# A four-layer model on eight cores: TensorE's instruction order, three semaphore clears instead of eight, later gate turns

## The chip, the cores and the metric

One Trainium2 chip, one program on all 8 cores, each core with its own 2 of 16 sequences and no traffic between cores. The metric is the device time of the slowest core in microseconds; lower is better.

## The reference, cut to what matters

Four layers, each an attention-like block and a feed-forward block, each followed by a residual and a layer norm. Activations are 16 sequences x 256 tokens x 128 features, float32.

```python
x = _layernorm(x + _L0_attn_ref(x, ...))   # a0: per token, 16 heads attend to each other, head size 8, rope
x = _layernorm(x + _L0_ffn_ref(x, ...))    # f0: 8 experts 128->256->128, gelu; router is an MLP; top 2
x = _layernorm(x + _L1_attn_ref(x, ...))   # a1: 16 heads of 64 over 256 tokens, softmax
x = _layernorm(x + _L1_ffn_ref(x, ...))    # f1: 2 shared + 8 routed experts, 512 wide, rmsnorm, biases, sigmoid router
x = _layernorm(x + _L2_attn_ref(x, ...))   # m2: selective scan, state 16
x = _layernorm(x + _L2_ffn_ref(x, ...))    # f2: 1 shared + 8 routed experts, 512 wide, silu, top 2 of logits
x = _layernorm(x + _L3_attn_ref(x, ...))   # a3: window of 3 keys, 16 heads of 8
x = _layernorm(x + _L3_ffn_ref(x, ...))    # f3: gate/up/down with 352 columns, blocks of 16 rounded to fp4

def fp4_quant_dequant(x):                  # used on f3's input and on its hidden values
    scale = max(abs(block)) / 6
    return _GRID[searchsorted(_MID, abs(x / scale))] * sign(x) * scale
```

## The kernel before, in words

The kernel is written engine by engine: each stage has one hand-ordered program for each of TensorE (PE), VectorE (DVE), ScalarE (ACT), GpSimd (POOL) and the DMA queue SP. Each engine runs its program in order, and semaphores are the only links between them. Eight stages follow one another, called through `run` (L234): a0, f0, a1, f1, m2, f2, a3, f3. A stage's setup for a later stage (weights split into a high and a low part) runs inside an earlier one through `ahead`.

`run` puts the five programs into a block (L244). The block ends with a drain of each engine and a barrier over all of them. Behind it `run` clears the stage's semaphores on POOL (L265) and goes through a second barrier (L266). This happens after each of the eight stages.

A core holds 512 tokens as two sequences, s = 0 and 1, of 256 tokens each. Exact float32 products are made of three passes (`mm3`, L60): high x high, low x high, high x low. `Tail` ends a stage: residual (L88) plus result on PE, statistics and normalisation on DVE, the power on POOL, and the turned copy for the next stage on PE, ACT and DVE. `keep_running(bank, n)` (L272) issues n matmuls of zeros, 256 columns each, whose result nobody reads; we call them keepers.

**a0.** DVE multiplies queries and keys for each of four 128-token tiles n = 0..3 (`qk_products`), PE sums the products of tiles 0, 1 and 3 (`sum_scores`, L533), DVE takes the maximum and subtracts it (`shift`, L632), ACT takes the exponential, DVE multiplies with the values (`pv_products`), PE or DVE sums them, DVE divides (`normalise`), and `project(s)` brings both tiles of a sequence through the output weights.

**The mixtures f0, f1, f2** (`mixture`) go over NU = experts x ht pieces k of 128 hidden columns (ht 2 in f0, 4 in f1 and f2; NU 16, 40, 36). PE's step k is: `hidden(k)` (three passes into one of four banks), `gates_turned` if k == GT, `gate(r)` for the routed expert r that is due, `outward(k - 3)`. ACT applies the activation (L900), DVE or ACT copies the rounded high part (L1154, L909), DVE subtracts it for the low part (L1163), and for k == GT DVE makes the low part of the turned gates (`low_gates`, L1100) after its low part of piece k. `gate(0)` waits for `low_gates`. ACT's and DVE's loops use the same schedule:

```python
GT = 4 if router == "mlp" else 2
def gate_at(r): return max((n_shared + r) * ht, GT + 1 + r)
def gated_at(r): return min(max((n_shared + r + 1) * ht - 1 + LAG, gate_at(r)), NU - 1)
```

`gated(r)` on DVE multiplies expert r's output with its gate; its output lies in one of two banks, so that the first piece of expert r + 2 waits for it (f0: `outward(4)` waits for `gated(0)`). f1 also has a root-mean-square norm: PE turns it, ACT makes two scaled high parts RH (L895), DVE two low parts RL (L1127), one each for shared and routed experts.

**a3** ends with the products of the output weights (L2114) after the residual and a bias row. **f3** codes x of both sequences on DVE (`code`, L154 to L176), PE multiplies with gate and up weights (`gate_up`, L2272), ACT takes silu, DVE multiplies (`h`, L2325), DVE codes h of both sequences (704 columns each), PE turns the codes (L2291) and multiplies with the down weights (L2297).

## Time and profile before

| what | value |
|---|---|
| time, median of 2 runs | 530.52 us (527.37 to 533.68) |
| the profiled execution's own time | 524.68 us |
| its span, slowest core | 522.9 us |
| spans of the other cores | 518.6 to 522.9 us |
| PE busy | 440.2 us, 84% |
| DVE busy | 399.4 us, 76% |
| ACT, POOL busy | 46%, 41% |
| mean granted TensorE clock | 0.91 to 0.93 by core |

The stages end at about 55, 101, 220, 299, 388, 457, 482 and 522 us of the span. The time outside the span is 1.8 us. A granted clock of 1.00 is 2.4 GHz, 0.50 is 1.2 GHz.

### The profile page before, as it was taken

Reading aid. Unit: us, or ns where it says so; the run is one execution under the profiler, and the core shown is the slowest. Engines: PE = TensorE matmul, PEld = TensorE weight load, DVE = VectorE, ACT = ScalarE, POOL = GpSimd, SP = SyncE. Lnnn points to the kernel's source line nnn. Section 1 sums busy time; section 2 is a strip of 40 time slices with the busy share of each in tenths; the row PEclk is TensorE's granted clock in tenths of the full one; section 3 lists DMA queues with packets and bytes.
Section 4 is the critical chain, followed back from the end, with each engine's and each line's share of the span. In section 5 each row is a group of like instructions: output and inputs, shape, how many; then the busy total and the mean of one; then the engine's idle time right before and its main releaser. Section 6 shows DMA issues by size and latency. Waiting matters only on the chain. (4 is left out here: it accounts for less than half of the span.)

```text
span 522.9 us, 6881 instructions; the slowest of 8 cores (518.6 to 522.9 us)
## 1 busy us (share of the span) xinstructions
PE 440.2 (84%) x2298; PEld 322.0 (62%) x2298; DVE 399.4 (76%) x785; ACT 239.1 (46%) x420; POOL 212.7 (41%) x198
## 2 busy tenths in 40 slices
PE   7978879878999999889999863988778999965674
PEld 5856546666889998767777721222256777754363
DVE  5796577665988875388888668999868888666695
ACT  2340736025443544357776358555416776240320
POOL 2782115323534540404663341777711565222131
PEclk9787979996999999979999975899999999997698
DMA  6900300050000000026220040000003220000000
GB/s 173 292 10 2 80 1 1 20 153 0 1 1 1 3 1 21 0 82 147 96 92 2 1 142 0 0 2 0 1 13 108 81 67 0 1 1 0 2 0 20
DMA packets 10875, 21.14 MB, mean 40 GB/s; under 512 B 3060, under 2 KB 5720, under 8 KB 10776
## 3 DMA queue, kind: packets, MB, share of 16 engines
q1 hardware_dynamic: 10376, 18.72, 12.0%
q0 software_dynamic: 320, 1.84, 1.5%
q8 instruction: 18, 0.29, 0.2%
q10 hardware_dynamic: 144, 0.15, 0.1%
q14 instruction: 17, 0.14, 0.1%
HBM read 20.44 MB, written 0.26 MB: 40 GB/s over the span
## 5 line engine op out<-in xcount | busy, mean ns | idle before, releaser
L1163 DVE TENSOR_TENSOR f_hl<-bank,f_hh 128x512 fp32r<-128x512 f32 x92 | 63.1, 689 | 3.6 <-ACT f_hh L909 1.2
L854 POOL TENSOR_TENSOR f_w_l<-f_w_in,f_w_h 128x1024 fp32r<-128x1024 f32 (+1 forms) x19 | 41.2, 2167 | 48.9 <-ACT f_w_h L880 48.9
L1154 DVE CAST f_hh<-bank 128x512 fp32r<-128x512 f32 x69 | 47.6, 690 | 12.0 <-ACT bank L900 6.8
L272 PE MATMUL bank<-still 128*128 128x256 bf16 x358 | 49.2, 297 | 3.2 <-PEq L266 2.1
L1813 POOL TENSOR_TENSOR m_hc<-m_h,m_cs 128x512 f32<-128x512 f32 x32 | 40.6, 1270 | 24.5 <-DVE m_h L1971 24.5
L867 POOL TENSOR_TENSOR f_acc<-f_acc,f_tmp 128x512 f32<-128x512 f32 x20 | 25.9, 1293 | 56.6 <-DVE f_tmp L1115 56.6
L1895 PE MATMUL bank<-m_hc,idF 128*128 128x512 f32 x64 | 37.3, 671 | 9.9 <-POOL m_hc L1813 9.8
L272 PEld LDWEIGHTS bank<-still 128*128 128x128 bf16 x358 | 37.4, 106 | 11.7 <-issue 3.5
L1355 POOL TENSOR_TENSOR a_up_in<-a_up_in 128x256 f32<-128x256 f32 x32 | 24.0, 762 | 50.2 <-DVE a_up_in L1648 49.9
L900 ACT ACTIVATE bank<-bank 128x512 f32<-128x512 f32 x52 | 30.3, 584 | 24.2 <-PE bank L64 24.1
L62 PE MATMUL bank<-f_hh,f_w_h 128*128 128x512 f32 x92 | 40.7, 442 | 0.0
L1971 DVE TENSOR_TENSOR_SCAN m_h<-bank,m_dbu 128x512 f32<-128x512 f32 x32 | 38.8, 1216 | 0.0
L64 PE MATMUL bank<-f_hl,f_w_h 128*128 128x512 f32 x92 | 36.6, 397 | 0.0
L63 PE MATMUL bank<-f_hh,f_w_l 128*128 128x512 f32 x92 | 36.3, 394 | 0.0
L900 ACT ACTIVATE bank<-bank,f_b 128x512 f32<-128x512 f32 x40 | 26.4, 659 | 16.2 <-PE bank L64 15.2
L1851 ACT ACTIVATE bank<-m_delta,m_a 128x510 f32<-128x510 f32 x32 | 22.1, 690 | 23.4 <-DVE m_h L1971 23.2
L1537 PE MATMUL bank<-a_va,a_pt 128*128 128x65 f32 x256 | 30.9, 275 | 0.0
L1537 PEld LDWEIGHTS bank<-a_va,a_pt 128*128 128x128 f32 x256 | 29.8, 192 | 0.9
L1387 ACT ACTIVATE a_pt<-bank 128x512 f32<-128x512 f32 x32 | 18.7, 595 | 24.8 <-PE bank L1522 24.8
L1895 PEld LDWEIGHTS bank<-m_hc,idF 128*128 128x128 f32 x64 | 10.1, 195 | 30.3 <-POOL m_hc L1813 29.8
L1659 DVE TENSOR_REDUCE a_negm<-bank 128x2 f32<-128x512 f32 x32 | 22.1, 690 | 7.0 <-PE bank L1496 6.5
L1648 DVE TENSOR_TENSOR a_up_in<-bank,a_cs 128x512 f32<-128x512 f32 x32 | 21.3, 687 | 6.9 <-PE bank L1470 6.7
(391 smaller groups left out, 1148.0 us busy)
## 6 DMA issues: line engine op xcount, KB each, us to landing
f_w_in<-in_f_w SPq DMA_DIRECT2D x19, 512.0 KB, 5.1
a_up_in<-in_a_up SPq DMA_DIRECT2D x5, 512.0 KB, 5.6
f_w_in<-in_f_w SPq DMA_DIRECT2D x8, 256.0 KB, 5.2
m_sel<-in_m_sel POOLq DMA_DIRECT2D x1, 1024.0 KB, 11.6
f_sel<-in_f_sel POOLq DMA_DIRECT2D x3, 256.0 KB, 6.7
a_fw_in<-in_f_w SPq DMA_DIRECT2D x1, 576.0 KB, 5.5
a_cs<-in_a_cs SPq DMA_DIRECT2D x2, 256.0 KB, 7.2
a_wout<-in_a_wout SPq DMA_DIRECT2D x1, 512.0 KB, 9.8
```

Source lines behind the costliest of these rows:

```text
L62: nc.tensor.matmul(out, wh, xh, start=start, stop=False)
L63: nc.tensor.matmul(out, wl, xh, start=False, stop=False)
L64: return nc.tensor.matmul(out, wh, xl, start=False, stop=stop)
L272: self.nc.tensor.matmul(bank[:, 0:T], self.still[:, 0:P], self.still[:], start=True, stop=True)
L854: pool.tensor_tensor(w_l[:, e % WR, :], w_in[:, e % RAW, :], w_h[:, e % WR, :].bitcast(F32), ALU.subtract).then_inc(w_low, 1)
L900: act.activation(hidden, hidden, act_fn, bias=b1[:, k:k + 1] if biases else 0.0).then_inc(h_act, 1)
L1154: v.tensor_copy(hh[:, k % HR, :], hidden).then_inc(h_high, 1)
L1163: v.tensor_tensor(hl[:, k % HR, :], hidden, hh[:, k % HR, :].bitcast(F32), ALU.subtract).then_inc(h_split, 1)
L1537: m = nc.tensor.matmul(out, pt[:, n % NP, k * T + t * P:k * T + (t + 1) * P], va[:, k, h, :], start=(k == 0), stop=(k == KC - 1))
L1813: pool.tensor_tensor(hc[:, q % RC, :], h[:, q % RH, :], cs[:, n % 2, :], ALU.mult).then_inc(hc_done, 1)
L1895: nc.tensor.matmul(ps[bY[k]][:], self.idF[:], hc[:, q % RC, :], start=(n == 0), stop=(n == NST - 1)).then_inc(sum_done, 1)
L1971: v.tensor_tensor_scan(h[:, q % RH, :], dA[q % RA], dbu[:, q % RD, :], 0.0, ALU.mult, ALU.add).then_inc(h_done, 1)
```

## The change

`run` takes an argument `clear`; only f0, m2 and f3 clear the semaphores and pass the second barrier. In a0 the biases and the rope tables get a semaphore each, `queries(1)` and the values' products go ahead of other PE work, twelve keepers before `sum_scores(0)` go, the residual goes ahead of the last tile's division, `project(1)` goes ahead of the first tail's turn, and DVE's `pv_products(3)` goes ahead of the first tail's statistics. In the mixtures GT grows by two, f0 has pieces 0, 1 and 3 rounded by ACT also, and in f1 RL 0 is made ahead of the second choice, RL 1 after piece 1, with PE's waits split to match. a1 has 32 keepers for 44 in its head, 11 for 8, and six more at c = 1 and c = 2. a3 has residual and bias ahead of the 14 keepers and 30 keepers at its end. f3 starts with 30 keepers, does all of sequence 0 first on PE and ACT, and DVE's h of sequence 1 is made inside the coding of sequence 0, behind L161.

```diff
-    def dve_scaled(self, link, N):
+    def dve_scaled(self, link, N, between=idle):
...
         link(v.tensor_tensor(self.blocks(v_), self.blocks(self.ab[:, 0:N]), self.wide(self.rsc, N), ALU.mult))
+        between(v)
...
             a0_room.close()
-            self.run(f0())
+            self.run(f0(), clear=True)
...
             f2_setup, f2 = self.mixture(f2_room, "logits", ACT.Silu, 1, 4, high_by="vector")
-            self.run(m2(), f2_setup)
+            self.run(m2(), f2_setup, clear=True)
...
             a3_room.close()
-            self.run(f3())
+            self.run(f3(), clear=True)
...
-    def run(self, main, *setups):
+    def run(self, main, *setups, clear=False):
...
-        nc.clear_and_free_semaphores(self.group_sems)
-        nc.all_engine_barrier()
-        self.group_sems = []
+        if clear:
+            nc.clear_and_free_semaphores(self.group_sems)
+            nc.all_engine_barrier()
+            self.group_sems = []
...
         vec, cs = sb("vec", [P, 6]), sb("cs", [P, 2 * T])
-        w_loaded, up_loaded, tables_loaded, loaded = (sem("weights_loaded"), sem("raising_loaded"), sem("tables_loaded"),
-                                                      sem("constants_loaded"))
+        w_loaded, up_loaded, vec_loaded, cs_loaded, loaded = (sem("weights_loaded"), sem("raising_loaded"), sem("biases_loaded"),
+                                                              sem("tables_loaded"), sem("constants_loaded"))
...
             sp.dma_start(up_in[:], I["a0_up"]).then_inc(up_loaded, 16)
-            for dst, src in ((vec, "a0_vec"), (cs, "a0_cs")):
-                sp.dma_start(dst[:], I[src]).then_inc(tables_loaded, 16)
+            sp.dma_start(vec[:], I["a0_vec"]).then_inc(vec_loaded, 16)
+            sp.dma_start(cs[:], I["a0_cs"]).then_inc(cs_loaded, 16)
...
-        TABLES, LOADED = 16 * 2, 16 * 3
+        LOADED = 16 * 3
...
                 load.scalar(act)
-                act.wait_ge(tables_loaded, TABLES)
+                act.wait_ge(vec_loaded, 16)
...
                 def project(s):
+                    if s == 0:
+                        pe.wait_ge(self.x_loaded, 32)
+                        pe.wait_ge(loaded, LOADED)
+                    pe.wait_ge(on_done[s], 1)
+                    tail[s].pe_residual()
...
                     m.then_inc(ont_ps[s], 1)
-                    if s == 0:
-                        pe.wait_ge(self.x_loaded, 32)
-                        pe.wait_ge(loaded, LOADED)
-                    tail[s].pe_residual()
...
                 queries(0)
+                queries(1)
...
                 keys(0)
-                queries(1)
                 keys(1)
+                for s in range(S):
+                    raised(s, 2, bB[s][:, T:2 * T]).then_inc(v_ps[s], 1)
...
                 turn_tokens(1)
-                for s in range(S):
-                    raised(s, 2, bB[s][:, T:2 * T]).then_inc(v_ps[s], 1)
-                self.keep_running(vtok_bank, 12)
...
                 blend(2)
-                self.keep_running(bA[0], 14)
+                self.keep_running(bA[0], 18)
+                project(1)
                 tail[0].pe(pe)
-                project(1)
-                self.keep_running(bA[0], 16)
+                self.keep_running(bA[0], 20)
                 tail[1].pe(pe)
-                self.keep_running(bA[0], 6)
+                self.keep_running(bA[0], 9)
...
                 link = Chain(dve, dchain)
-                dve.wait_ge(tables_loaded, TABLES)
+                dve.wait_ge(vec_loaded, 16)
...
+                dve.wait_ge(cs_loaded, 16)
...
                 pv_products(2)
+                pv_products(3)
                 tail[0].dve_stats(dve, link)
-                pv_products(3)
...
         LAG = 3
-        GT = 4 if router == "mlp" else 2
+        GT = 6 if router == "mlp" else 4
...
-                return k % 4 == 2
+                return k % 4 == 2 or small and k < 4
...
                     for g in range(2):
+                        if g:
+                            act.wait_ge(rl_done, 1)
...
                         if rms and e in (0, n_shared):
-                            pe.wait_ge(rl_done, 1 if e == 0 else 2)
+                            pe.wait_ge(rh_done, 1 if e == 0 else 2)
...
                     xh, xl = x_parts(e)
-                    mm3(nc, ps[bH[k % HP]][:], w_h[:, e % WR, s], w_l[:, e % WR, s], xh, xl).then_inc(h_ps, 1)
+                    out, high, low = ps[bH[k % HP]][:], w_h[:, e % WR, s], w_l[:, e % WR, s]
+                    nc.tensor.matmul(out, high, xh, start=True, stop=False)
+                    nc.tensor.matmul(out, low, xh, start=False, stop=False)
+                    if rms and j == 0 and e in (0, n_shared):
+                        pe.wait_ge(rl_done, 1 if e == 0 else 2)
+                    nc.tensor.matmul(out, high, xl, start=False, stop=True).then_inc(h_ps, 1)
...
                     if not rms:
-                        self.keep_running(ps[bR if router == "mlp" else bG], 16 if router == "mlp" else 10)
+                        self.keep_running(ps[bR if router == "mlp" else bG], 12 if router == "mlp" else 6)
...
                 if rms:
-                    self.keep_running(ps[bO[1]], 5)
+                    self.keep_running(ps[bO[1]], 20)
...
                     m.then_inc(rnt_ps, 1)
-                    self.keep_running(ps[bO[1]], 10)
+                    self.keep_running(ps[bO[1]], 5)
...
                 def rms_low(g):
-                    dve.wait_ge(rh_done, 2)
+                    dve.wait_ge(rh_done, g + 1)
...
                     choose_first()
+                if rms:
+                    rms_low(0)
+                if router != "mlp":
...
                 if rms:
-                    rms_low(0)
                     set_gates()
-                    rms_low(1)
...
                                     ALU.subtract).then_inc(h_split, 1)
+                    if rms and k == 1:
+                        rms_low(1)
...
                 issued = {"values": 0, "turns": 0}
-                self.keep_running(ps[bMISC], 44)
+                self.keep_running(ps[bMISC], 32)
...
                 m.then_inc(xnt_ps, 1)
-                self.keep_running(ps[bMISC], 8)
+                self.keep_running(ps[bMISC], 11)
...
                             project(c, r)
+                    if c in (1, 2):
+                        self.keep_running(ps[bST[0]], 6)
...
                 ahead(pe)
+                for s in range(S):
+                    pe.wait_ge(v_kept[s], 1)
+                    tail[s].pe_residual()
+                    nc.tensor.matmul(tail[s].out_ps, one_row[:], bo[:], start=False, stop=False)
...
                 for s in range(S):
-                    tail[s].pe_residual()
-                    nc.tensor.matmul(tail[s].out_ps, one_row[:], bo[:], start=False, stop=False)
-                for s in range(S):
...
                     mm.then_inc(tail[s].y_ps, 1)
+                self.keep_running(bC[0], 30)
...
                 input_turned(0)
-                silu(0, 0)
+                for t in range(KC):
+                    silu(0, t)
                 input_turned(1)
-                silu(0, 1)
-                for t in range(KC):
-                    silu(1, t)
-                for s in range(S):
+
+                def h_sign(s):
...
                     fp4[s].act_sign(act, h[s][:], NH, sign_done[s])
+
+                h_sign(0)
+                for t in range(KC):
+                    silu(1, t)
+                h_sign(1)
...
+                self.keep_running(bank[0][0], 30)
                 turn_input(0)
-                gate_up(0, 0)
+                for t in range(KC):
+                    gate_up(0, t)
                 turn_input(1)
-                gate_up(0, 1)
...
                     pe.wait_ge(h_done[s], 1)
-                    self.keep_running(bank[s][3], (55, 16)[s])
+                    tail[s].pe_residual()
+                    self.keep_running(bank[s][3], (50, 20)[s])
...
                     m.then_inc(hqt_ps[s], 1)
-                    tail[s].pe_residual()
...
-                def code(s, src, N, n):
+                def code(s, src, N, n, between=idle):
...
                     dve.wait_ge(sign_done[s], 2 * n - 1)
-                    fp4[s].dve_scaled(link, N)
+                    fp4[s].dve_scaled(link, N, between)
...
                     fp4[s].dve_rounded(xq[s][:].rearrange("p c d -> p (c d)"), NX).then_inc(q_done[s], 1)
-                for s in range(S):
+                def gated(s):
...
                     m.then_inc(h_done[s], 1)
+
+                def second(v):
+                    gated(1)
+
+                gated(0)
...
                     dve.wait_ge(h_done[s], 1)
-                    code(s, h[s][:], NH, 2)
+                    code(s, h[s][:], NH, 2, (second, idle)[s])
...
                 for s in range(S):

```

## Rows read from the trace of the kernel before

**Rows 1.** The page, part 1: busy time, share of the span, instructions.

```profile
PE 440.2 (84%) x2298; PEld 322.0 (62%) x2298; DVE 399.4 (76%) x785; ACT 239.1 (46%) x420; POOL 212.7 (41%) x198
```

**Rows 2.** Spans and mean granted TensorE clock of the cores, core 4.

```profile
core 4: 522.9 us, clock 0.913
```

**Rows 3.** Lines 244, 265, 266 at two borders: durations ns, first and last start us.

```profile
L244 PEldq EVENT_SEMAPHORE  x1: 51/51/51, 55.4 to 55.4; - x1
...
L265 POOLq EVENT_SEMAPHORE_RANGE_CLEAR  x1: 463/463/463, 55.6 to 55.6; - x1
...
L266 PEldq EVENT_SEMAPHORE  x1: 51/51/51, 56.3 to 56.3; - x1
...
L244 PEldq EVENT_SEMAPHORE  x1: 51/51/51, 220.4 to 220.4; - x1
...
L266 PEldq EVENT_SEMAPHORE  x1: 51/51/51, 221.1 to 221.1; - x1
```

**Rows 4.** Timeline, first stage: start us, us, engine, line, operation [idle before <-releaser].

```profile
6.67 0.82 ACT L449 ACTIVATE a_lat_h<-bank,a_vec 32x256 fp32r<-32x256 f32 x2 [1.74 <-DMA a_cs<-in_a_cs]
...
15.03 2.74 PE L272 MATMUL bank<-still 128*128 128x256 bf16 x12
...
25.93 0.42 DVE L632 TENSOR_REDUCE a_mx<-bank 128x16 f32<-128x256 f32 x1 [3.01 <-PE bank L533]
...
40.55 0.49 DVE L282 BATCH_NORM_STATS2 a_stats<-bank 128x6 f32<-128x128 f32 x2 [1.32 <-PE bank L557]
...
51.26 0.50 DVE L282 BATCH_NORM_STATS2 a_stats<-bank 128x6 f32<-128x128 f32 x2 [2.96 <-PE bank L557]
```

**Rows 5.** Timeline of f0, the first mixture.

```profile
68.89 1.06 PE L963 MATMUL bank<-idF,f_G 128*64 128x128 f32 x4 [3.95 <-DVE f_G L1095]
...
82.32 0.39 PE L62 MATMUL bank<-XH,f_w_h 128*128 128x512 f32 x1
...
84.34 0.39 PE L62 MATMUL bank<-XH,f_w_h 128*128 128x512 f32 x1
...
85.74 0.39 PE L62 MATMUL bank<-XH,f_w_h 128*128 128x512 f32 x1
```

**Rows 6.** Timeline, head of a1.

```profile
104.80 1.12 DVE L1625 TENSOR_SCALAR a_pt<-X,a_mv,a_rs 128x128 f32<-128x128 f32 x4 [1.12 <-POOL a_rs L1344]
...
106.98 0.60 PE L1449 MATMUL bank<-idF,a_pt 128*128 128x128 f32 x4
```

**Rows 7.** Stretch of a1: busy us by engine, then granted clock, DMA.

```profile
118.00:126.00 8.00, 6.43 (x25) 5.23 (x24) 3.13 (x6) 3.44 (x8) 2.32 (x3) 0.51 0.00 0
```

**Rows 8.** Timeline, head of f1.

```profile
228.53 0.79 PE L62 MATMUL bank<-f_RH,f_w_h 128*128 128x512 f32 x1
...
230.22 0.66 ACT L900 ACTIVATE bank<-bank,f_b 128x512 f32<-128x512 f32 x1 [1.31 <-PE bank L64]
```

**Rows 9.** Timeline, head of f2.

```profile
399.35 0.50 PE L974 MATMUL bank<-f_gst,f_sel 64*128 64x512 f32 x1
...
401.28 0.39 PE L62 MATMUL bank<-f_hh,f_w_h 128*128 128x512 f32 x1
...
401.36 0.69 DVE L1163 TENSOR_TENSOR f_hl<-bank,f_hh 128x512 fp32r<-128x512 f32 x1
```

**Rows 10.** Timeline, end of a3.

```profile
475.09 0.75 DVE L2153 TENSOR_TENSOR a_on<-a_o,bank 128x256 f32<-128x256 f32 x2
...
478.17 1.16 PE L2114 MATMUL bank<-a_wo,a_on 128*128 128x128 f32 x8
```

**Rows 11.** Timeline of f3, the last stage.

```profile
490.95 0.43 DVE L176 SCALAR_TENSOR_TENSOR f_xq<-f_code,f_signscale 128x256 f32<-128x256 f32 x1
...
497.04 0.53 DVE L2325 TENSOR_TENSOR f_h<-bank,f_silu 128x352 f32<-128x352 f32 x1 [0.66 <-ACT f_silu L2245]
...
500.00 1.59 DVE L162 TENSOR_SCALAR f_upper<-f_scaled 128x704 f32<-128x704 f32 x1
...
501.62 0.53 DVE L166 TENSOR_SCALAR f_code<-f_scaled 128x704 f32<-128x704 f32 x1
```

## The prediction

> **What bounds the kernel now.** The table of busy shares comes first: TensorE (PE) is busy 84% of the span [rows 1], but a share over eight stages says little. The spans of the cores show that the slowest core has a mean granted clock of 0.913 [rows 2]. As the two levels are 1.00 and 0.50, that is (1 - 0.913) x 2 x 522.9 = 91 us at 1.2 GHz. So PE's busy time holds idle matmuls and slow ones. Then I read the timeline of each stage's head and end, and looked for the wait that ends last. The long middles of a1, f1, m2 and f2 are untouched by the change, and I cost them at nothing. What is left are five borders, the choice of experts at the heads of the mixtures, all of a0, the end of a3, and f3, where DVE sets the time: its coding chain has no holes except where h is made.
>
> I sum against the profiled execution, 522.9 us of span and 524.7 us of time. The median of the two runs shown, 530.5, is 1.1% above it; a gain of some 20 us is nearly the same number on both.
>
> **Borders.** Line 244's barrier opens at 55.4 and line 266's at 56.3: 0.9 us for clear and second barrier; at 220.4 and 221.1 it is 0.7 [rows 3]. All engines wait there, so it lies on the path. Five borders lose it (behind a0, a1, f1, f2, a3), 5 x 0.8 = 4.0 us. The block's own drain and barrier stay. The three clears left take more semaphores each; a clear lasted 0.46 [rows 3], so I allow 0.2 for them: **-3.8**, from -3.3 to -4.5.
>
> **a0.** Four steps, all on DVE's chain. (1) ACT's high latents waited 1.74 us for the rope table, which only DVE's rope needs; PE's latents were ready some 0.4 us before 6.67 [rows 4]. -0.4; queries(1) fills PE meanwhile. (2) Twelve keepers at 15.03 took 2.74 us, 0.23 each, at half clock [rows 4], while tile 0's products were already made. PE's sums therefore came late, and DVE waited 3.01 us for tile 1's [rows 4]. Without the keepers the sums start when the products are there. DVE's own work up to that point then ends last, save half a microsecond: -2.5. If PE stays slow longer for want of the keepers, only -1.2. (3) DVE waited 1.32 us for project(0) at 40.55 [rows 4]; with pv_products(3) ahead of it there is work instead: -1.3. pv_products(3) needs its exponential, which ACT makes much earlier. (4) At the end DVE waited 2.96 us for project(1) [rows 4]. Residual and first turn go out of that chain; the transposes, ACT's copy and the output product stay: -1.2, bounds -0.8 and -1.5. The tail's POOL step moves behind POOL's setup work, which has ended by then; its cover is DVE's normalise. Sum **-5.4**, bounds -3.7 and -6.0.
>
> **f0.** PE stood 3.95 us before the gates' turn, until DVE's choice was made [rows 5]. With GT = 6, two more steps come first: hidden(5), hidden(6), outward(1), outward(2). A step without a gate takes 85.74 - 84.34 = 1.40 [rows 5], so 2.8 us of the hole are filled. A step with a gate takes 84.34 - 82.32 = 2.02 [rows 5]; there are still eight of them. But gated(0) moves from DVE's k = 5 to 7, and outward(4), in step 7 too, waits for it: an activation (0.66 [rows 8]), a gate copy of about the same, a product of 0.69 [rows 9], minus what PE still has to do. That new hole costs about 1.0. Three copies moved from DVE to ACT shorten DVE's way to the choice by less than one copy, as hl waits for ACT instead; what they free is cover. **-1.8**, bounds -3.5 (the clock stays up) and +1.0 (the second hole is full size and the twelve keepers delay the turn).
>
> **a1.** The head's normalised x was ready at 104.80 + 1.12 = 105.92, but 44 keepers held PE until 106.98 [rows 6]. With 32 the transposes wait for DVE instead: -1.05. The keepers at c = 1 and 2 stand ahead of a maximum. In 118 to 126 us PE was granted 0.51 and busy 6.43 us [rows 7]. If the twelve keep it fast, half of that comes back, of which waits hide most; if they don't, they cost 12 x 0.23 = 2.7 at half clock [rows 4], partly in waits. I take -0.4, bounds -3 and +1.5. Sum **-1.4**.
>
> **f1.** PE's first product began at 228.53, after RL 0, which stood behind the whole choice; ACT's first activation began at 230.22 after a wait of 1.31 for PE [rows 8]. With RL 0 ahead of the second choice PE is done before ACT has made RH 1 (which now waits for RL 0) and loaded gelu's table. So the wait of 1.31 goes, and ACT starts about 1.1 earlier. RL 1 now stands behind piece 1 on DVE, one more pass of about 0.7, ahead of the low parts of pieces 2 and 3; PE sits on step 3 at that time and has turned gates to do. **-1.2**, bounds -2.0 and +1.0.
>
> **f2** is the one place where the change should hurt. gate(0) started at 399.35, right behind low_gates, which DVE made after the low part of piece 2. With GT = 4 it comes after the low part of piece 4, which lies at 401.36 [rows 9] and starts 0.7 earlier without low_gates in front: low_gates ends about 402.0. PE's step 5 holds gate(0), so outward(2), at 401.28 before [rows 9], starts near 402.4. From there PE sets the stage's pace. The keepers saved and the hole at 395 filled are worth nothing as DVE's chain ends later. **+1.2**, bounds -0.3 and +3.0 (half clock after that hole).
>
> **a3.** DVE had divided both sequences at 475.84, yet PE began the output product at 478.17, as residual and bias stood between [rows 10]. Moved up, they lie in a stretch in which PE waits for the exponential: that wait is their cover; if it were gone they would cost their 2.3 us again. The 30 keepers at the end last 3.4 us at full clock (0.11 each, half of 0.23), DVE's tail about as long: at most +0.2. **-2.3**, bounds -1.5 and -3.0.
>
> **f3.** DVE ended the second coding at 490.95 + 0.43 = 491.38, and h was complete only at 497.04 + 0.53 = 497.57 [rows 11]: 6.2 us with 4 x 0.53 of own work, 4.1 idle. PE at half clock and the order (0,0), input 1, (0,1) made it so. With sequence 0 done first, both of its h parts follow at 491.4; the first coding step starts, sequence 1's h goes in behind L161, ACT's silu(1,0) and (1,1) being due at about that time. L162 then starts about 4.1 us earlier than 500.00. It took 1.59 us beside POOL's signed scale, L166 with the same columns 0.53 [rows 11]; 1.05 us of h work now lie between, so POOL is done: -1.0 for one of the two. The shared port is what the Trainium skill describes (SBUF — State Buffer, SBUF: two separate sides): an exclusive lock for the whole instruction, the loser blocked. By that rule L162 starts clean only if POOL's instruction has ended; the trace agrees (1.59 against 0.53). Against this I set 0.5 for PE at half clock in the last product, as 20 keepers leave a longer hole there. **-4.6**, bounds -3.0 and -6.0.
>
> **Sum.** -3.8 - 5.4 - 1.8 - 1.4 - 1.2 + 1.2 - 2.3 - 4.6 = -19.3: 505.4 on the profiled execution, 511.2 on the median. I take **510**.
>
> TensorE's idle time is where the Trainium skill (TensorE: Matmul & The Clock Gate, What's actually happening) speaks against parts of this: "the default state is throttled, and activity releases the throttle". Fewer keepers in a0, f0, f2 would by that rule leave slow stretches; that is the third rival.
>
> **Rivals.** (A) The waits come back in another place: in a0 the sums at half clock replace the keepers (-1.2 for -2.5) and project(1) gains nothing, in f0 the hole moves to outward(4) whole (0), in f1 RL 1 delays DVE (0), in f3 ACT's sign of sequence 0, now ahead of silu 1, makes h late (-2.5). Then -3.8 - 2.9 + 0 - 1.0 + 0 + 1.5 - 2.0 - 2.5 = -10.7, time 519. For it: each place has a queue in which one more wait is enough. Against: the terms of rows 3, 4, 10 and 11 are waits for work that simply moves out.
>
> (B) The clock stays up where keepers were added: of the 91 us at half clock some 16 more go, in a1, a3 and f3, and with PE on the path in a third of them it is worth 3 to 5 more: 506.
>
> (C) Slower than before. Half clock in new holes: a0 without its twelve keepers, f0 in 64 to 68, f1 after step 3, f2 at 395 and 400, f3's end. The longest spell shown covers all of 118 to 126 [rows 7]. A spell of 8 us busy costs 4 us where PE is on the path; six give 24, against a gain of 19: about 535. It decides from some 40 us more at half clock. Against it: the added keepers, and the long mixtures run at 1.00 once started.
>
> (D) The clears cost nothing in fact, as the block's barrier waits for a drain in any case, and the engines' next programs start no earlier: 515. Against it: nothing but POOL's clear lies between the two barriers.
>
> **How the numbers follow.** Forecast, -15 to -24: 0.60. A: 0.22. B: 0.06. C: 0.04. D: 0.08. Faster by over 2% (which is about what a measurement of this kernel can tell from no change) needs under 519.9: the forecast, B, D and half of A, 0.85. Within 2%: the rest of A, 0.12. Slower 0.03. The range takes in A and B and the step from the profiled execution to the median: 500 to 521.
>
> **What would show it.** Right: line 266 only three times; stages a0 and f3 shorter by 5 each without the border, a3 by 2; DVE's wait before the second L632 pair gone; L162 once at about 0.55; in f2 gate(0) later than before. Wrong: granted clock of 0.5 in stretches of a0, f0 or f1 that had 1.0; L162 starting less than 3 us earlier; a hole before outward(4) in f0 over 2 us.

## The result and the profile after

The changed kernel took 515.97 us in the median (515.41 to 525.24, 11 runs), the kernel before 527.75 us on the same chip: ratio 0.9788, 95% interval 0.977 to 0.9806. That is 11.2 us or 2.1% faster. The interval reaches 0.9806: the kernel is faster, but that the gain is over 2% is not settled. I had forecast 510 in a range of 500 to 521, that is -19.3 us on the profiled execution. The time lies in the range, but of the forecast gain only 58% came, and between the two profiled executions 9.7 us, one half. Some luck is in the closeness to 510: over ten runs the kernel before took 527.75 us, 2.8 less than the 530.52 that I had added from. The profiles of e5 (cores 0 to 3) and e8 (cores 2 to 7) are of disturbed executions, with a granted clock of 0.81 over most of f1 and m2, so their totals are not used.

The page of the changed kernel, parts 1, 2 and 5: TensorE's busy time, its granted clock over 40 slices in tenths, and the group of the idle matmuls (the keepers), line 274 now.

```profile
PE 443.1 (86%) x2361; PEld 323.4 (63%) x2361; DVE 395.0 (77%) x782; ACT 240.9 (47%) x423; POOL 212.1 (41%) x198
...
PEclk9798989898999999999999965999997899997998
...
L274 PE MATMUL bank<-still 128*128 128x256 bf16 x421 | 55.8, 291 | 3.5 <-PEq L268 2.1
```

Beside [rows 1], PE is busy for 3 us more in a span 9 us shorter: there are more idle matmuls. The spans of its cores, two of the eight:

```profile
core 4: 512.8 us, clock 0.935
core 5: 513.8 us, clock 0.934
```

Core 4 stood at 522.9 us and 0.913 [rows 2]. So (1 - 0.935) x 2 x 512.8 = 67 us are still at 1.2 GHz, 24 fewer than the 91 of before.

An eight-stage kernel is compared stage by stage. All engines meet in a barrier at a stage's end, so the moment at which the block's barrier opens (line 244, now 245) cuts every core's span into eight. Here are the medians of the eight cores, from one profiled execution of each kernel. "Own" is the difference without the border's part, which is read from the time between that barrier and the first work behind it. The two last columns are the time spent at half clock; one stretch at half clock is called a spell below.

| stage | before | changed | own | forecast | half clock before | changed |
|---|---|---|---|---|---|---|
| a0 | 54.7 | 50.9 | -3.8 | -5.4 | 13.7 | 13.7 |
| f0 | 45.7 | 44.1 | -0.7 | -1.8 | 6.8 | 3.4 |
| a1 | 118.1 | 117.9 | -0.3 | -1.4 | 5.1 | 5.1 |
| f1 | 78.4 | 77.3 | -0.3 | -1.2 | 6.8 | 0.0 |
| m2 | 89.0 | 88.6 | +0.3 | 0 | 23.9 | 25.6 |
| f2 | 69.4 | 72.8 | +2.7 | +1.2 | 3.4 | 6.8 |
| a3 | 24.9 | 23.1 | -0.8 | -2.3 | 6.8 | 5.1 |
| f3 | 39.7 | 34.8 | -4.1 | -4.6 | 15.1 | 6.9 |
| borders | | | -2.7 | -3.8 | | |
| sum | | | -9.7 | -19.3 | | |

In this pair every sign I forecast is right (m2's zero apart), and every stage came out worse than forecast. One profile is one draw, though: in a second one of the changed kernel (e12) the own differences, against the same profile of before, are -3.1, -0.7, +0.3, -0.3, +0.3, +1.2, -0.4 and -4.9, with the borders -10.3. So a1's sign is not certain, and f3 gained more than forecast there. Where the two profiles differ, the spells differ: f2 took 72.8 us with 6.8 at half clock and 71.4 with 3.4.

**Borders.** Where the clear is gone, the first work starts 0.05 us behind the barrier, and it started 0.78 to 1.03 behind it before: 0.94, 0.79, 0.73, 0.97 and 0.74 saved, 4.2 in all. The clears that are left eat a third of that. Lines 267 and 268 of the changed kernel, core 4 (durations ns min/median/max, first and last start us):

```profile
L267 POOLq EVENT_SEMAPHORE_RANGE_CLEAR  x3: 681/737/871, 96.9 to 511.8; - x3
...
L268 PEldq EVENT_SEMAPHORE  x3: 51/51/51, 97.8 to 512.7; - x3
```

A clear took 0.46 in [rows 3]; these take 0.68 to 0.87, with a longer drain ahead. a1 starts 0.08 later behind its border, f2 0.75 later, and the end behind the last barrier is 1.28 where it was 0.64. Net -2.7.

**The stages** in the timeline of core 4 (start us, duration us; ahead of the arrow the idle time before the instruction, behind it what ended it), in the order a0, f0, f1, f2, a3, f3:

```profile
14.03 6.59 PE L535 MATMUL bank<-a_prod,idF 128*128 128x256 f32 x16 [1.08 <-DVE a_prod L616]
...
24.54 0.42 DVE L634 TENSOR_REDUCE a_mx<-bank 128x16 f32<-128x256 f32 x1 [2.14 <-PE bank L535]
...
44.25 2.13 PE L274 MATMUL bank<-still 128*128 128x256 bf16 x18
46.21 0.60 PE L88 MATMUL bank<-X,idF 128*128 128x256 f32 x2
...
48.33 0.50 DVE L284 BATCH_NORM_STATS2 a_stats<-bank 128x6 f32<-128x128 f32 x2 [2.49 <-PE bank L560]
...
60.87 0.51 PE L62 MATMUL bank<-f_hh,f_w_h 128*128 128x512 f32 x1 [1.32 <-DVE f_hl L1174]
...
63.05 0.50 PE L62 MATMUL bank<-f_hh,f_w_h 128*128 128x512 f32 x1 [0.52 <-DVE f_hl L1174]
...
68.47 0.49 PE L984 MATMUL bank<-f_gst,f_sel 64*128 64x512 f32 x1 [0.59 <-DVE f_gst L1110]
70.47 0.47 PE L62 MATMUL bank<-f_hh,f_w_h 128*128 128x512 f32 x1 [1.50 <-DVE f_acc L1125]
...
223.53 1.82 ACT L905 ACTIVATE bank<-bank,f_b 128x512 f32<-128x512 f32 x3
...
395.38 0.79 PE L984 MATMUL bank<-f_gst,f_sel 64*128 64x512 f32 x1 [2.18 <-DVE f_gst L1110]
...
470.28 1.98 PE L2130 MATMUL bank<-a_wo,a_on 128*128 128x128 f32 x8 [1.25 <-DVE a_on L2170]
...
472.05 4.32 PE L274 MATMUL bank<-still 128*128 128x256 bf16 x30
...
474.12 0.73 DVE L98 TENSOR_SCALAR X<-bank,a_meanvar,a_rstd 128x128 f32<-128x128 f32 x2 [0.16 <-POOL a_rstd L109]
...
489.36 0.52 DVE L163 TENSOR_SCALAR f_upper<-f_scaled 128x704 f32<-128x704 f32 x1
...
504.08 2.53 PE L2319 MATMUL bank<-f_wd,f_hqt 128*128 128x128 f32 x12 [0.96 <-ACT f_hqt L2281]
```

a0: the wait before DVE's second pair fell from 3.01 [rows 4] to 2.14 and is not gone. The sums start with the products, at 14.03 and not 17.57, but the first sixteen take 6.59 us, nearly all of it at half clock. The waits of 1.32 and 2.96 [rows 4] became 0 and 2.49; in front of that last one stand 18 idle matmuls that end 1 us after DVE's last piece is there.

f0: the hole of 3.95 [rows 5] became four, 1.32 + 0.52 + 0.59 + 1.50 = 3.93. The first gate product starts 15.8 us after the stage's first matmul (52.64), and started 16.0 after it before.

f2: the first gate product comes 12.95 us after the stage's first matmul, and came 10.32 after it before (399.35 in [rows 9], whose first matmul started at 389.03).

a3: the output product started 19.5 us after the stage's first matmul before (478.17 in [rows 10], first matmul at 458.64) and starts 16.5 after it now (first matmul at 453.79), 3.0 earlier. But the thirty idle matmuls behind it take 4.32 us and end at 476.4, 1.5 after DVE's last pass. They took the gain back.

f3: the first bounded pass of 704 columns (L162, now L163) comes 12.7 us after the stage's first work (476.67) and took 0.52; it came 16.6 after it before (500.00, first work at 483.39) and took 1.59 [rows 11]. The last product takes 2.53 at half clock where it took 1.60.

a1, core 5, where keepers lie. Before, and then changed:

```profile
101.70 6.63 PE L272 MATMUL bank<-still 128*128 128x256 bf16 x44 [2.02 <-PEq L266]
108.17 0.60 PE L1449 MATMUL bank<-idF,a_pt 128*128 128x128 f32 x4
...
120.14 0.50 PE L1496 MATMUL bank<-a_KH,a_QH 64*128 64x256 f32 x2
```

```profile
97.50 5.32 PE L274 MATMUL bank<-still 128*128 128x256 bf16 x32 [2.13 <-PEq L268]
102.65 0.60 PE L1462 MATMUL bank<-idF,a_pt 128*128 128x128 f32 x4
...
114.53 0.83 PE L274 MATMUL bank<-still 128*128 128x256 bf16 x6
115.29 0.50 PE L1509 MATMUL bank<-a_KH,a_QH 64*128 64x256 f32 x2
```

From the first idle matmul to the transposes it is 6.47 before and 5.15 now: the head gives 1.32 on a core with a spell there, and 1.0 on one at full clock (4.80 and 3.79). But four cores have that spell now, and two had it before. To the second pair of scores it is 18.44 and 17.79: the second six have taken 0.65 of it back. And the half clock of [rows 7] comes all the same.

### The profile page after: what moved, and what is told of

Read it like the earlier page. It is cut to its first block and busy times, and to the rows that moved or that the text cites. A ratio compares the mean times of both kernels' runs of the same rounds, so it can differ in the third digit from the quotient of the medians.

```text
span 513.8 us, 6946 instructions; the slowest of 8 cores (507.8 to 513.8 us)
## 1 busy us (share of the span) xinstructions
PE 443.1 (86%) x2361; PEld 323.4 (63%) x2361; DVE 395.0 (77%) x782; ACT 240.9 (47%) x423; POOL 212.1 (41%) x198
## 3 DMA queue, kind: packets, MB, share of 16 engines
q0 software_dynamic: 320, 1.84, 1.7%
## 5 line engine op out<-in xcount | busy, mean ns | idle before, releaser
L274 PE MATMUL bank<-still 128*128 128x256 bf16 x421 | 55.8, 291 | 3.5 <-PEq L268 2.1
L1165 DVE CAST f_hh<-bank 128x512 fp32r<-128x512 f32 x66 | 45.5, 690 | 14.4 <-ACT bank L905 10.0
L274 PEld LDWEIGHTS bank<-still 128*128 128x128 bf16 x421 | 43.3, 105 | 12.4 <-issue 3.8
L62 PE MATMUL bank<-f_hh,f_w_h 128*128 128x512 f32 x92 | 41.8, 454 | 5.8 <-DVE f_hl L1174 4.3
L1400 ACT ACTIVATE a_pt<-bank 128x512 f32<-128x512 f32 x32 | 18.7, 594 | 23.9 <-PE bank L1535 23.9
L62 PEld LDWEIGHTS bank<-f_hh,f_w_h 128*128 128x128 f32 x92 | 17.7, 193 | 17.1 <-DVE f_hl L1174 7.6
```

The source lines that it names most:

```text
L62: nc.tensor.matmul(out, wh, xh, start=start, stop=False)
L274: self.nc.tensor.matmul(bank[:, 0:T], self.still[:, 0:P], self.still[:], start=True, stop=True)
L1165: v.tensor_copy(hh[:, k % HR, :], hidden).then_inc(h_high, 1)
```

## The experiments

All times are medians; "stage" numbers are medians of the cores from barrier to barrier, as in the table. Comparisons were made in three groups of four kernels, e1 to e4, e5 to e8, e9 to e12. In these groups the kernel before took 532 to 535 us, more than in the first comparison (see e12); so the kernels are compared with the changed kernel's 515.97 and, in e12, 515.73 us, and ratios to the kernel before are given only for completeness.

**e1: clears behind every stage again.**

```diff
-    def run(self, main, *setups, clear=False):
+    def run(self, main, *setups, clear=True):
```

> The changed kernel with the clear and the second barrier behind every stage again. In the changed kernel's trace the first matmul of a stage starts 0.06 us after the block's barrier where the clear is gone, and 0.73 to 0.97 us in the kernel before; but 1.26 and 1.53 us where a clear was kept, and 1.4 us pass behind the last one. Theory 1 (what a clear costs grows with the semaphores it takes, so that three big ones give back part of the gain): this run is 2.7 us above the changed kernel, some 518.7, with the five heads at 0.73 to 0.97 again and the ends of f0, m2 and f3 shorter by 0.1, 0.75 and 0.7. Theory 2 (the work behind a border starts no earlier for it, rival D): no difference, within 0.5 us, and the stages themselves shorter by what the heads get longer.

517.19 us (a fourth execution took 549.55), ratio 0.970 (0.9656 to 0.9744): 1.5 above the changed kernel of e12. The first matmuls stand 0.99, 0.84, 0.79 and 1.03 behind the barrier again, and 0.79 in f3. The clears on core 4:

```profile
L267 POOLq EVENT_SEMAPHORE_RANGE_CLEAR  x8: 222/304/464, 50.9 to 512.3; - x8
```

Theory 1 as to the borders: eight clears of 0.22 to 0.46 against three of 0.68 to 0.87, 2.7 us by the heads. The total shows 1.2 less; the stages between moved too: f1 got 3.4 us of half clock (79.3), f0 (43.5) and f2 (70.6) lost as much. Rival D falls.

**e2: f2's gates turned at unit 2.**

```diff
-        GT = 6 if router == "mlp" else 4
+        GT = {"mlp": 6, "sigmoid": 4, "logits": 2}[router]
-   self.keep_running(..., 12 if router == "mlp" else 6)
+   self.keep_running(..., 12 if router == "mlp" else 10)
```

> The changed kernel with the third mixture f2 alone turning its gates at unit 2 again, with ten keepers. Theory 1 (the late turn makes gate(0) late and PE slow): f2 shorter by 2.7 us in the median of the cores (72.8 to some 70.1 from barrier to barrier), first gate product 10.3 us after the stage's first matmul and not 12.9, the half clock of 3.4 us behind it gone, total 513.3. Theory 2 (f2 is longer for another reason, as the split of the three matmuls, or what m2 leaves behind): f2 shorter by under 1 us and total 515 to 516.

514.71 us, ratio 0.9654 (0.9628 to 0.9679). f2 took 70.1 on all eight cores, 2.7 less than 72.8. First matmul and first gate product, timeline of core 4:

```profile
382.58 0.24 PE L62 MATMUL bank<-f_wrh,XH 128*128 128x8 f32 x1 [1.77 <-PEq L268]
...
392.88 0.50 PE L984 MATMUL bank<-f_gst,f_sel 64*128 64x512 f32 x1
```

10.3 us, as before the change. Theory 1. Against cores of the changed kernel with the same 3.4 us at half clock (71.4) it is 1.3 less; the rest is the spell that went. The total fell by less: in this execution a0 (52.2), a3 (24.1) and f3 (35.8) took 1.0 to 1.3 more, and a1 (118.6) 0.7, with the same code.

**e3: turns back in f0 and f1, halfway in f2.** 

```diff
-        GT = 6 if router == "mlp" else 4
+        GT = {"mlp": 4, "sigmoid": 2, "logits": 3}[router]
-   self.keep_running(..., 12 if router == "mlp" else 6)
+   self.keep_running(..., 16 if router == "mlp" else 6)
```

> The changed kernel with the turn at unit 4 and sixteen keepers again in f0, at unit 2 in f1, and at unit 3 (between old and new) in f2; ACT's three extra copies stay. Theory 1 (in f0 the hole of 3.95 us at the turn was only spread over four holes of 1.32, 0.52, 0.59 and 1.50, as DVE's choice and its low parts end last either way): f0 longer by under 1 us, 44.1 to 44.1 to 45.0, with one hole of 3 to 4 us again. Theory 2 (the two more steps did fill 2 us of it): f0 longer by 1.5 to 2. In f1 the first gate is used only at step 8: 77.3 within 0.2. In f2 the low part of the gates stands one piece earlier on DVE: 1.3 us of the 2.7 come back, and if the half clock goes too, all of it. Total 515 to 516 by theory 1, 516 to 517 by theory 2.

515.68 us, ratio 0.9674 (0.9641 to 0.9706). f0 took 42.8, 1.3 **less** than with the late turn: neither theory. Core 1, f0:

```profile
62.49 1.06 PE L973 MATMUL bank<-idF,f_G 128*64 128x128 f32 x4 [2.59 <-DVE f_G L1105]
...
65.86 0.49 PE L984 MATMUL bank<-f_gst,f_sel 64*128 64x512 f32 x1
```

The hole at the turn is 2.59, not 3.95, and the first gate product is 14.6 us after the first matmul, 1.2 to 1.4 earlier than in either kernel. f1: 77.4, unchanged. f2: the first gate product came 1.3 earlier, as expected, but the stage took 73.0: all eight cores have a spell of 3.4 us some 14 us into the stage, which five had in the changed kernel. Only the full step of e2 is without it on all.

**e4: four groups of idle matmuls resized.** 

```diff
-                self.keep_running(bA[0], 18)
+                self.keep_running(bA[0], 8)
-                    if c in (1, 2):
+                    if c == 1:
-                self.keep_running(bC[0], 30)
+                self.keep_running(bC[0], 16)
-                    self.keep_running(bank[s][3], (50, 20)[s])
+                    self.keep_running(bank[s][3], (50, 36)[s])
```

> The changed kernel with four groups of idle matmuls resized, each in a stage of its own: 18 to 8 ahead of the second projection in a0, the six at c = 2 in a1 out, 30 to 16 behind a3's last product, 20 to 36 ahead of f3's last transposes. Theory 1 (three of them hold PE at work that was ready, the fourth lets the clock fall): a0 shorter by 0.8 (the residual started 1.0 us after its input was there), a1 by 0.65, a3 by 1.4 (they end 1.5 us behind DVE's last pass), f3 by 0.9 (its last product took 2.53 us at half clock and 1.60 before): total 512.2. Theory 2 (without them the clock falls where they stood, and the work behind them takes as much longer): each of a0, a1 and a3 unchanged within 0.3 with 3.4 us more at half clock, f3 unchanged as the hole stays: total 515 to 516.

510.55 us, ratio 0.9578 (0.9533 to 0.9623), 5 us below the changed kernel. The waits are as theory 1 has them. Core 4, a0 and f3:

```profile
44.59 1.04 PE L274 MATMUL bank<-still 128*128 128x256 bf16 x8
...
47.58 0.50 DVE L284 BATCH_NORM_STATS2 a_stats<-bank 128x6 f32<-128x128 f32 x2 [1.40 <-PE bank L560]
...
499.17 1.60 PE L2319 MATMUL bank<-f_wd,f_hqt 128*128 128x128 f32 x12 [0.96 <-ACT f_hqt L2281]
```

The wait of 2.49 is 1.40. a3 took 21.7 (-1.4) and f3 34.0 on all cores, where it had spread from 33.9 to 35.3. In a1, cores with the same time at half clock are 0.4 to 0.7 faster (116.8 for 117.2, 117.9 for 118.6). a0 as a whole is not shorter, 51.4 for 50.9: the stretch from the third maximum to the last statistics is (22.9 for 23.5), but the third maximum came at 24.4 and not 23.6, with the same code ahead of it. These are some 3 of the 5 us. The rest shows as missing spells on five cores, in f0 (42.6), whose code is the same, and in a1 (115.5); that the resizing sent them away is not shown.

**e5: a0's twelve keepers, f0's turn and copies, f1's head as before.**

```diff
+                self.keep_running(vtok_bank, 12)
                 sum_scores(0)
-                return k % 4 == 2 or small and k < 4
+                return k % 4 == 2
```

with GT = 4 and 16 keepers, and f1's lines of the diff undone.

> The changed kernel with three places as they were, each in a stage of its own: a0's twelve idle matmuls ahead of the sums; all of f0's turn (unit 4, sixteen keepers) and without ACT's three extra copies; f1's head (both low parts of the normalised x behind the whole choice, five and ten keepers). a0: theory 1 (the twelve cost as much PE time as they save in clock, so their removal was worth little): a0 within 0.5 us of the changed kernel's median of 50.9, and fewer cores with a spell of half clock between 11 and 20 us; theory 2 (their removal was worth the forecast 2.5 us): 53 or more. f0: it was 42.8 with the turn at 4 and ACT's copies kept; if the copies matter 43.3 to 43.8, if not 42.8. f1: theory 1 (the new order gains 0.8 at the first activation and loses most of it again by the end): 77.6; theory 2 (all of it was lost in half clock at the head, which the keepers remove): 78.5 and more, with a spell at f1's head. Total near 515 by theories 1, 518 by theories 2.

Its total, 524.23, is not used. a0: 50.8, with the twelve back, against 50.9 (and 50.9 to 52.2 in the five profiles that have the changed kernel's a0): their removal was worth nothing. Four cores had 6.8 to 10.2 us at half clock in a0 and took 49.2 to 50.6, the four with 13.7 took 51.0 to 52.0. Between 10 and 24 us four cores have at most 3.4 us at half clock, and none to two in those five profiles: the twelve may hold the clock on some cores and give PE's time for it. f0: 45.3. f1 on cores 4 to 7: 78.1, with 6.8 us at half clock at its head.

**e6: the joined kernel.** e4's diff, and:

```diff
-        GT = 6 if router == "mlp" else 4
+        GT = {"mlp": 4, "sigmoid": 4, "logits": 2}[router]
-   self.keep_running(..., 12 if router == "mlp" else 6)
+   self.keep_running(..., 16 if router == "mlp" else 10)
```

> The changed kernel with what the runs so far point to: the four groups of idle matmuls resized, the turn at unit 4 with sixteen keepers in f0, at unit 2 with ten in f2. Theory 1 (stages add up): the resized run's 510.6 less 2.7 in f2 (73.2 to 70.1 there) and less 0 to 1.3 in f0 (its fast spell was in part there already): 506.5 to 507.5. Theory 2 (what one stage wins, the clock takes in the next, since the spells move): 509 to 511.

507.94 us, ratio 0.9528 (0.9469 to 0.9586): a0 50.6, f0 42.8, a1 116.7, f2 70.1, a3 21.9, f3 34.0. The total is half a microsecond above theory 1: the gains add up.

**e7: the hole in a0 filled, the last six of a1 out.**

```diff
                 blend(0)
+                self.keep_running(bB[1], 22)
                 project(0)
-                    if c == 1:
-                        self.keep_running(ps[bST[0]], 6)
```

> The joined kernel with 22 idle matmuls in a0 between the first blend and the first projection, where PE stood still for 2.91 us, and without the last six in a1. Theory 1 (this hole makes the spell of half clock at 36 to 43 us): the spell is gone or halved on most cores, the second blend takes 4 us and not 6.7, and the wait for the second projection falls; a0 0.5 to 1 us shorter, 50 to 50.5 in the median. Theory 2 (the spell has another cause): it stays, and the 22 hold the projection up where they run at half clock: a0 the same or longer. a1 without the six: as long as with them, 115.5 to 118 with the number of spells as before, or 1.4 longer for each spell more.

509.18 us. In a0 the spell at 36 to 43 us is gone on all eight cores, and DVE's two statistics of the tail stand 3.64 us apart on all (3.6 to 4.2 in e6), but half of the cores now have a spell at the stage's end, and a0 is not shorter (51.3). In a1 four cores took 121.2 with 17 us at half clock. Cores 0 and 3 over a1 (window, then busy us of PE, PEld, DVE, ACT, POOL, then granted clock):

```profile
93.00:216.00 123.00, 112.98 (x913) 100.89 (x914) 85.58 (x195) 49.80 (x107) 48.62 (x62) 0.93 0.09 24
...
93.00:216.00 123.00, 111.56 (x938) 99.66 (x937) 88.06 (x207) 49.85 (x107) 50.31 (x64) 0.99 0.10 30
```

**e8: f3's order alone, in the kernel before.** The kernel before with

```diff
                 turn_input(0)
-                gate_up(0, 0)
+                for t in range(KC):
+                    gate_up(0, t)
                 turn_input(1)
-                gate_up(0, 1)
...
+                gated(0)
                 for s in range(S):
                     dve.wait_ge(h_done[s], 1)
-                    code(s, h[s][:], NH, 2)
+                    code(s, h[s][:], NH, 2, (second, idle)[s])
```

and ACT's order of the diff, but no keepers, and the residual where it was.

> The kernel before with nothing changed but f3's order: sequence 0's four products, its activations and h first, sign and scale of it next, sequence 1's h behind the scaling. No keepers are added, and the sums residual stays where it was. Theory 1 (the order is the gain): the bounded pass of 704 columns starts 3.0 to 3.9 us earlier than 16.6 us after the stage's first work and takes 0.53 the first time; f3 39.7 to 35.5 to 36. Theory 2 (the thirty keepers at the stage's head are the gain, as the products run at half clock without them): the pass starts under 2.5 us earlier, f3 37 or more.

f3 took 37.4 to 38.1 us on seven cores, 1.6 to 2.3 less than 39.7, and 39.0 on core 7. Core 0, a product, the bounded pass and the last product:

```profile
493.95 1.38 PE L2277 MATMUL bank<-f_wg,f_xqt 128*128 128x352 f32 x2
...
501.02 0.71 DVE L163 TENSOR_SCALAR f_upper<-f_scaled 128x704 f32<-128x704 f32 x1
...
516.57 2.07 PE L2302 MATMUL bank<-f_wd,f_hqt 128*128 128x128 f32 x12
```

The bounded pass comes 14.1 to 14.8 us after the stage's first work, 1.8 to 2.5 earlier than 16.6; in the changed kernel it comes 3.9 earlier. Theory 2: the products run at half clock (1.38 where they take 0.76 behind the thirty keepers), and about half of the gain is the keepers'. The last product took 2.07, as the hole ahead of it grew.

**e9: both together, and fewer in a0's tail.** To e6:

```diff
                 blend(0)
+                self.keep_running(bB[1], 22)
...
-                self.keep_running(bA[0], 20)
+                self.keep_running(bA[0], 14)
-                self.keep_running(bA[0], 9)
+                self.keep_running(bA[0], 6)
```

> The joined kernel with the 22 idle matmuls between a0's first blend and first projection, this time with a1's first six kept, and with fewer idle matmuls in a0's tail (20 to 14, 9 to 6). Theory 1 (the six at c = 1 keep a1 from the spell of 17 us that four cores of the run without them had; the 22 are harmless): no core above 118 in a1, a0 at 50.0 to 50.5, total 506 to 508. Theory 2 (the 22 in a0 shift the moments at which the clock is set, and this sent a1 into the long spell): again cores with 17 us at half clock and 121 us in a1, total 509 or more.

506.97 us, ratio 0.9549 (0.9429 to 0.9668), the lowest of all; no core above 117.9 in a1. a0 is 51.0, not the 50.0 to 50.5 of theory 1.

**e10: the joined kernel without the last six in a1.**

```diff
-                    if c == 1:
-                        self.keep_running(ps[bST[0]], 6)
```

> The joined kernel without the last six idle matmuls in a1 (those at c = 1), and nothing else. Theory 1 (the six matter): some or most cores have a spell of 10 us or more in a1 and 120 us or more there, total 509 to 511. Theory 2 (they don't; the long spell came of a0's 22): a1 at 115.5 to 118 on all cores, total 508 within 1.

510.35 us. Four cores had 10.2 us at half clock in a1 and took 119.4, the others 116.6 to 117.9; no core had 17. So the six are worth some 2 us in the median here (118.6 for 116.7), but the long spell of e7 did not come without the 22. Neither theory alone, as far as one profile of each can tell.

**e11: three single parts undone in the joined kernel.** ACT's extra copies; f1's head; in a3:

```diff
-                for s in range(S):
-                    pe.wait_ge(v_kept[s], 1)
-                    tail[s].pe_residual()
-                    nc.tensor.matmul(tail[s].out_ps, one_row[:], bo[:], start=False, stop=False)
                 self.keep_running(bD[0], 14)
...
                     mm.then_inc(rec_ps[s], 1)
+                for s in range(S):
+                    tail[s].pe_residual()
+                    nc.tensor.matmul(tail[s].out_ps, one_row[:], bo[:], start=False, stop=False)
```

> The joined kernel with three single parts of the change undone, each in a stage of its own: ACT's three extra copies in f0; f1's head (low parts behind the whole choice, five and ten keepers); in a3 residual and bias back behind the reciprocals. f0: if the copies are what gained there (44.7 to 46.0 without, 42.8 with them, turn at unit 4 in both) 44.7 or more; if that was only a spell of half clock more, 43.5 or less. f1: 78.1 with one spell of 6.8 us at its head, against 77.3 without. a3: by my forecast, in which they were 2.3 us on the path, 24.0; if PE at half clock made them that long, 1.3 to 1.5 more than the joined kernel's 21.9: 23.3. Total 512.

513.63 us. f0 43.9 for 42.8, with the same 3.4 us at half clock: the copies are worth 1.1. f1 77.4 on five cores, where the joined kernel has 77.3: the order at its head is worth nothing. These five have no half clock with the old five and ten keepers; the three others have 6.8 us of it (77.8 to 79.1). Core 1, f0's hole and ACT's first activation in f1:

```profile
64.07 0.87 PE L971 MATMUL bank<-idF,f_G 128*64 128x128 f32 x4 [3.94 <-DVE f_G L1103]
...
220.59 2.04 ACT L903 ACTIVATE bank<-bank,f_b 128x512 f32<-128x512 f32 x3 [1.08 <-PE bank L952]
```

Without the copies f0's hole is 3.94 again, with them 2.59: they bring DVE's choice forward. a3 26.4 for 21.9, more than any theory had. Its core 1 in three stretches, and its timeline:

```profile
456.00:460.00 4.00, 1.73 (x15) 1.27 (x12) 3.16 (x7) 2.96 (x4) 1.66 (x3) 1.00 0.00 0
460.00:464.00 4.00, 2.47 (x10) 2.36 (x11) 3.65 (x8) 0.00 (x0) 1.12 (x2) 0.53 0.00 0
464.00:468.00 4.00, 4.00 (x11) 2.05 (x10) 1.25 (x3) 0.00 (x0) 0.00 (x0) 0.50 0.00 0
```

```profile
464.44 1.06 PE L88 MATMUL bank<-X,idF 128*128 128x256 f32 x2
...
467.73 1.22 PE L2121 MATMUL bank<-a_bo,a_one_row 1*128 1x256 f32 x2
468.88 2.08 PE L2125 MATMUL bank<-a_wo,a_on 128*128 128x128 f32 x8
```

In 456 to 460 PE is busy for 1.73 of 4 us, and behind it everything runs at half clock. The four products moved up had filled that hole. On the one core that kept its clock (3.4 us at half) a3 took 23.6, 2.1 more than the joined kernel's cores with the same 3.4 (21.5).

**e12: the changed kernel again.**

> The changed kernel itself, on the same chip as the three others. The kernel before took 532.3 to 533.6 us in the last two comparisons and 524.7 to 527.9 in the first one, and the two differ by chip. Theory 1 (the kernel before suffers more from a chip's spells of half clock than the changed one): the changed kernel stays at 515.5 to 517 and the ratio is 0.968 to 0.972. Theory 2 (the chip is slower by a constant share): 520 to 521, ratio 0.979.

515.73 us, ratio 0.9722 (0.9628 to 0.9817). Theory 1 as to the changed kernel, which takes the same in both comparisons. The kernel before took 5 us more here (six runs at 532.7 to 534.2, one at 526.0). Each of the six has two or four cores with a mean granted clock of 0.86 to 0.87 and a span of 529 to 532 us; the one at 526.0 has no core below 0.906 and none over 524.2 us. e8's profile, whose code up to f3 is that of the kernel before, tells what such cores do: six have 0.861 to 0.867, and take 86 us in f1 instead of 78 at a granted clock of 0.81. By their clocks and spans the runs at 533 carry this, not a slower chip, and 0.9788, of the first comparison, is the ratio to keep. The spread of one kernel's stages is in this profile too: a0 51.5, a1 118.5, f2 71.4, a3 23.5 and f3 34.0, where the table has 50.9, 117.9, 72.8, 23.1 and 34.8.

## Why the prediction was right, and where its terms were too large

That the kernel is faster, and the range, were right, and so was the sign of each stage in the first pair of profiles. Over 2% is what the ratio says, but not the whole of its interval. The size came out near rival A's. Of my signs of being right, line 266 three times, L162 once at 0.52 and a later gate(0) in f2 came; a0, f3 and a3 fell short of 5, 5 and 2, and DVE's wait before the second pair of maxima is not gone. Of those of being wrong one came: half clock in a0 on cores that had full clock there. By its steps:

**Borders, -3.8 forecast, -2.7 measured.** The five heads gave 4.2, more than I had. The mis-sized term is "I allow 0.2" for the clears left: they cost 1.5.

**a0, -5.4 and -3.8.** Step (2), the twelve keepers, failed: -2.5 forecast, -1.4 on core 4, nothing between e5 and the changed kernel. In the median of the cores the third maximum comes at 24.3 before and at 23.6 both with the twelve (e5) and without: the 0.8 came of the other edits ahead of it. The row of 3.01 [rows 4] was that of a core in a slow spell. Core 1 of the kernel before, with the same twelve:

```profile
22.83 0.42 DVE L632 TENSOR_REDUCE a_mx<-bank 128x16 f32<-128x256 f32 x1 [0.48 <-PE bank L533]
```

Cores 1, 2, 3 and 7 had full clock there and waited half a microsecond. The changed kernel has half clock at this point on all eight. I had that outcome as a bound, "if PE stays slow longer", and took the other. Of step (1) nothing is seen: ACT's high latents start at 6.60 for 6.67, as their wait of 1.63 is now for PE's latents (L495), and DVE's first product starts at 11.68 and started at 11.55. Steps (3) and (4) together, from DVE's third maximum to the last statistics: 25.3 before on core 4, 23.8 now, -1.5 for -2.5 (-1.9 in the median of the cores). The eighteen keepers ahead of project(1) are what stood in for the residual that moved away; with eight of them (e4) it is 22.7.

**f0, -1.8 and -0.7.** "2.8 us of the hole are filled" was true and worth nothing. DVE's chain to the gates ended last, and two more low parts stand in front of it with the late turn; PE now waits for those instead, in two holes of 1.84 us that I didn't see, and at outward(4) for 1.50, which I had at 1.0. Against the same kernel with the turn at unit 4, the late turn costs 1.3 on cores with 3.4 us at half clock and 0.7 on those with none (42.6 in e4, 41.9 in e7). And the copies on ACT, which I dismissed as "cover", are worth 1.1: they bring the choice, and with it the end of the hole, forward. At equal half clock f0 gained nothing: 43.9 before (44.8 on cores 0 and 5, less 0.94 of border) and 44.1 now, both with 3.4. The -0.7 of the medians is the 3.4 us of half clock that went.

**a1, -1.4 and -0.3.** The head gave what it should, -1.0 to -1.3 for -1.05, but more cores had a spell in it, so that the transposes are only 0.35 earlier in the median. The keepers at c = 1 and 2, for which I took -0.4, are two things: the first six are worth some 2 us in the joined kernel (e10), the second six cost 0.65 on core 5 of the changed kernel (0.4 to 0.7 by e4). Against the kernel before, a1's time at half clock is the same, 5.1 us in the median; why the first six did not lower it there stays open.

**f1, -1.2 and -0.3.** ACT's first activation came 8.22 us after the first matmul and 8.97 before, -0.75 for the forecast -1.1. But the five cores of e11 at full clock have it at 8.29 with the old order, and its wait of 1.08 for PE: the wait went, and ACT starts 0.07 earlier, as RH 1 now waits 0.90 us for RL 0 (L900, core 4). The step that failed is "the wait of 1.31 goes, and ACT starts about 1.1 earlier"; the row was, again, that of a core in a spell. The first gate product came at 18.0 for 18.1 to 18.7. e11 puts the order at 0.1. What is left of the -0.3 is the clock, 0 for 6.8 us at half. That the ten more keepers gave it is not shown: five cores of e11 have none with the old keepers, and in e4 five have 3.4 with the new ones.

**f2, +1.2 and +2.7.** The mechanism was right: gate(0) behind the low part of piece 4. The size was not: it came 2.63 later and not 2.0, and on the cores with no more half clock than before the stage took 71.4, +1.3; the rest is a spell in the new hole, 72.8 and 74.3 with 6.8 and 10.2 us of it. I had this in the bound and not in the value.

**a3, -2.3 and -0.8.** The product did start 3 us earlier. "At most +0.2" for the thirty keepers failed: I costed them at full clock, 3.4 us, and they ran in part at half, 4.32, and held the barrier for 1.5. With sixteen a3 is 1.4 shorter. The move itself is worth what I had, 2.1 for 2.3, at equal half clock, and 4.5 where its hole lets the clock fall.

**f3, -4.6 and -4.1.** The pass came 3.9 earlier (4.1 forecast) and took 0.52 (0.53 forecast). The term for the last product at half clock was 0.5, and is 0.93 on core 4, but it is nothing on three cores here and on five in e12, where f3 as a whole comes to -4.9. But I gave the whole of the 4.1 to the order; e8 shows that the order alone is 1.8 to 2.5, and the head's keepers the rest. That the pass beside POOL's scale takes 1.59 and beside nothing 0.52 or 0.53 was seen again in every kernel here; the second such pass, still beside POOL's, kept its 1.59. In e8 POOL's instruction ended 0.32 us into the pass, which took 0.71. By the exclusive lock on the shared port that the Trainium skill describes (SBUF — State Buffer, SBUF: two separate sides) the pass waits until POOL's has ended; the trace agrees.

**The rivals.** A (waits come back elsewhere) was nearly what happened: -10.7 against -9.7, though mostly by other places than I had named; I named the right one in a0's sums, and in f0 for the 1.50 at outward(4), not for the whole hole. So A's number is in part luck. C's mechanism, half clock in new holes, is real in a0, f2 (1.4) and f3's end (0.9), but far from 24 us, since more time at half clock went than came (91 to 67 us on core 4). Its rule (the Trainium skill, TensorE: Matmul & The Clock Gate, What's actually happening), that throttled is the default and activity releases it, agrees with e11's a3 (busy for 1.73 of 4 us, then half clock) and with a1 (six idle matmuls less, 8.5 us at half in the median for 3.4). B's 16 us less at half clock were 24, but the keepers that gave them also cost time. D is out by e1, though its number, 515, is the nearest to the time.

## What to carry to other kernels

Read a wait's row on several cores before it becomes a term: the same instruction waited 3.0 us on four cores and 0.5 on four, by the clock alone. Compare stages at equal time at half clock, and profile a kernel twice before a difference of a microsecond is believed. An idle stretch filled by moving work only pays if the engine that ended the wait gets less to do; ask what that engine does now in front of the thing waited for. Idle matmuls are worth their place only up to the moment at which the next real input is there, counted at half clock; a group that ends later holds its queue or its barrier. Four such sizes came with 5 us less in all, of which the stages account for some 3.
